# Context chunks rounded by feature halves, and a new order of queries, value weights, keys and maxima

**Profile.** One profiled execution on the slowest core, in us unless ns is written; L12 is line 12 of the kernel. 1 busy time (PEld: TensorE's weight loads), 2 busy tenths in 40 slices (PEclk: granted clock), 3 DMA queues, 4 the chain that ended last, 5 costly groups with the idle time before them and its releaser, 6 DMA issues.

```text
span 88.1 us, 2617 instructions; the slowest of 8 cores (86.7 to 88.1 us)
## 1 busy us (share of the span) xinstructions
PE 79.2 (90%) x1105; PEld 60.8 (69%) x1105; DVE 49.9 (57%) x105; ACT 39.4 (45%) x93; POOL 28.9 (33%) x51
## 2 busy tenths in 40 slices
PE   5978698996999999999999899999999999999950
PEld 1335566955889788999777798887784595578710
DVE  0072655957678430869768099945271644436820
ACT  5032799755233346392621855721276156313200
POOL 7000000099999003966660879510000200000000
PEclk9999999999999999999999999999999999999997
DMA  0989999999750000000000000000000000000001
GB/s 17 259 185 295 294 303 323 263 251 302 253 216 15 0 0 0 7 0 7 0 0 7 4 7 7 0 7 0 7 0 0 0 7 0 0 0 7 0 0 30
DMA packets 2716, 6.77 MB, mean 77 GB/s; under 512 B 328, under 2 KB 1168, under 8 KB 2576
## 3 DMA queue, kind: packets, MB, share of 16 engines
q1 hardware_dynamic: 2704, 6.60, 26.0%
HBM read 6.53 MB, written 0.07 MB: 75 GB/s over the span
## 4 chain that ended last, share of the span: by engine, by line
PE 64%; DVE 13%; DMA 9%; ACT 5%; issue 3%; SPq 2%; DVEq 0%
PE banks L487 11%; DMA raw<-ctx_dram 9%; PE banks L573 8%; PE banks L587 6%; PE banks L808 4%; PE banks L609 4%; DVE maxima L1034 4%; PE banks L569 4%; PE banks L641 3%; PE banks L423 2%; PE banks L539 2%; PE banks L526 2%; PE banks L723 2%; PE banks L473 2%; DVE k_lo L1019 2%
## 5 line engine op out<-in xcount | busy, mean ns | idle before, releaser
L405 POOL TENSOR_TENSOR p_sum<-probs 128x256 f32<-128x256 f32 x22 | 15.5, 733 | 13.3 <-ACT probs L904 11.5
L1034 DVE TENSOR_REDUCE maxima<-banks 128x2 f32<-128x896 f32 (+4 forms) x11 | 15.1, 1369 | 7.8 <-PE banks L539 5.2
L904 ACT ACTIVATE probs<-banks 128x512 f32<-128x512 f32 (+1 forms) x28 | 13.7, 570 | 11.8 <-PE banks L573 11.8
L573 PE MATMUL banks<-qb_lo,k_hi 64*128 64x256 f32 (+1 forms) x52 | 8.0, 277 | 0.0
L573 PE MATMUL banks<-qb_hi,k_lo 64*128 64x256 f32 (+1 forms) x52 | 8.0, 278 | 0.0
L573 PE MATMUL banks<-qb_hi,k_hi 64*128 64x256 f32 (+1 forms) x52 | 8.0, 277 | 0.0
L587 PE MATMUL banks<-probs,v 128*32 128x128 f32 (+1 forms) x208 | 7.5, 276 | 0.4 <-ACT probs L904 0.2
L487 PE MATMUL banks<-wv_hi,ctx_hi 128*128 128x256 f32 (+1 forms) x26 | 7.8, 300 | 0.0
L867 ACT ACTIVATE v<-banks 128x512 f32<-128x512 f32 (+1 forms) x7 | 4.0, 568 | 8.0 <-PE banks L487 7.9
L487 PE MATMUL banks<-wv_lo,ctx_hi 128*128 128x256 f32 (+1 forms) x26 | 7.3, 281 | 0.0
L487 PE MATMUL banks<-wv_hi,ctx_lo 128*128 128x256 f32 (+1 forms) x26 | 7.3, 280 | 0.0
(11 more groups left out here) (183 smaller groups left out, 168.1 us busy)
## 6 DMA issues: line engine op xcount, KB each, us to landing
ew<-expert_w_dram SPq DMA_DIRECT2D x1, 2048.0 KB, 15.4
raw<-ctx_dram SPq DMA_DIRECT2D x1, 450.0 KB, 9.3
raw<-ctx_dram SPq DMA_DIRECT2D x2, 224.0 KB, 5.8
raw<-ctx_dram SPq DMA_DIRECT2D x1, 448.0 KB, 7.9
lqkv<-l_wqkv_dram SPq DMA_DIRECT2D x1, 384.0 KB, 9.7
with_wk<-with_wk_dram SPq DMA_DIRECT2D x1, 264.5 KB, 3.6
raw<-ctx_dram SPq DMA_DIRECT2D x1, 256.0 KB, 4.0
wq<-wq_dram SPq DMA_DIRECT2D x1, 256.0 KB, 8.5
```

What stands on the lines that cost most here:

```text
L405: pool.tensor_tensor(p_sum[n // 2 % PS][w][:], at[:, 0], at[:, 1], ALU.add).then_inc(psum_ready, 1)
L573: ins = pe.matmul(s_banks(s)[w][0:r, j * 2 * P:(j + 1) * 2 * P], kk[half, c, t * P:t * P + r], qq[half, c].rearrange("p h q -> p (h q)"), ...
L904: act.activation(probs[s % PR][w][0:r, 0:n].rearrange("p t m -> p (t m)"), s_banks(s)[w][0:r, 0:n * 2 * P], ACT.Exp, scale=DH ** -0.5).the ...
L1034: dve.tensor_reduce(out, src[:, :, 0:at.stop - at.start], AX.X, ALU.max).then_inc(m_taken, 1)
```

**Starting point.**

| | before |
|---|---|
| time, median of 3 runs | 89.48 us (89.43 to 91.56) |
| the profiled execution's own time | 89.85 us |
| its span | 88.1 us (cores 86.7 to 88.1) |
| TensorE busy | 79.2 us, 90% of the span |
| VectorE busy | 49.9 us, 57% |
| ScalarE busy | 39.4 us, 45% |
| GpSimd busy | 28.9 us, 33% |
| DMA share of the chain that ended last | 9% |

**Computes.**

```python
# x: (8, 64, 256), ctx: (8, 1601, 256), 16 heads of 16 features
x = x + xattn(_layernorm(x), ctx, ctx, Wq, bq, Wk, bk, Wv, bv, Wo, bo)
x = x + attn(_layernorm(x), ...)      # two causal self-attentions over the 64 rows
x = x + ffn(_layernorm(x), ...)       # top-1 of 8 experts

# xattn
qh = split_heads(q @ Wq + bq)
kh = split_heads(k @ Wk + bk)
vh = split_heads(v @ Wv + bv)
attn = softmax(qh @ kh.T / sqrt(16))
return merge(attn @ vh) @ Wo + bo
```

**Patch.** Every chunk is rounded in two instructions, one for each feature half, on ScalarE and again on VectorE, with a semaphore step for each half; the third chunk (n = 2) is also loaded as two transfers, as the second was before. A key product takes its six terms in another order: both `ctx_hi` terms of the first half, both of the second, then the two `ctx_lo` terms. ScalarE reads out the queries and rounds the value weights ahead of the keys of chunks 2 and 3; GpSimd splits the value weights ahead of its key parts. In `FRONT` the maxima rounds move later, with two or three value tiles between two of them. In `SCORES` one P item moves behind two A items.

```diff
--- before.py
+++ after.py
@@ -101,13 +101,15 @@
 STEPS = [(c, k) for c in range(DC) for k in range(NK)]
 NS = len(STEPS)
 FRONT = [("K", 0, 0), ("K", 1, 0), ("K", 0, 1), ("K", 1, 1), ("K", 0, 2), ("X",), ("K", 1, 2), ("Q",), ("K", 0, 3),
-         ("M", 0, 0), ("K", 1, 3), ("M", 0, 1), ("V", 0), ("V", 1), ("V", 2), ("M", 0, 2), ("V", 3), ("V", 4), ("V", 5),
-         ("M", 0, 3), ("V", 6), ("V", 7), ("V", 8), ("SHIFT", 0), ("V", 9), ("M", 1, 0), ("V", 10), ("V", 11), ("V", 12)]
+         ("K", 1, 3), ("M", 0, 0), ("V", 0), ("V", 1), ("M", 0, 1), ("V", 2), ("V", 3), ("V", 4), ("M", 0, 2), ("V", 5),
+         ("V", 6), ("V", 7), ("M", 0, 3), ("V", 8), ("V", 9), ("V", 10), ("SHIFT", 0), ("V", 11), ("M", 1, 0), ("V", 12)]
+
+HALVED = (1, 2)
 
 
 SCORES = [("S", 0), ("S", 1), ("R", 0), ("P", 0), ("C",), ("R", 1), ("S", 2), ("S", 3), ("R", 2), ("P", 1), ("P", 2), ("A", 0),
           ("R", 3), ("S", 4), ("S", 5), ("R", 4), ("P", 3), ("P", 4), ("A", 1), ("A", 2), ("R", 5), ("S", 6), ("P", 5), ("A", 3),
-          ("A", 4), ("SHIFT", 1), ("P", 6), ("S", 7), ("S", 8), ("P", 7), ("A", 5), ("A", 6), ("S", 9), ("S", 10), ("P", 8),
+          ("A", 4), ("SHIFT", 1), ("P", 6), ("S", 7), ("S", 8), ("A", 5), ("A", 6), ("P", 7), ("S", 9), ("S", 10), ("P", 8),
           ("P", 9), ("S", 11), ("S", 12), ("A", 7), ("P", 10), ("P", 11), ("A", 8), ("A", 9), ("S", 13), ("A", 10),
           ("A", 11), ("A", 12), ("A", 13), ("B",), ("P", 12), ("P", 13)]
 KV_ITEMS = [i for i in FRONT if i[0] == "K" or (i[0] == "V" and i[1] % 2 == 0)]
@@ -222,7 +224,7 @@
 
         late_loaded = sem("late_loaded")
         x_loaded = sem("x_loaded")
-        half_loaded, half_ready = [sem(f"half_loaded{c}") for c in range(DC)], sem("half_ready")
+        half_loaded = {n: [sem(f"half_loaded{n}{c}") for c in range(DC)] for n in HALVED}
         wq_loaded, wk_loaded, wv_loaded = sem("wq_loaded"), sem("wk_loaded"), sem("wv_loaded")
         ctx_loaded = [sem(f"ctx_loaded{n}") for n in range(NCH)]
         bo_loaded, wo_loaded = sem("bo_loaded"), sem("wo_loaded")
@@ -311,14 +313,16 @@
             flat = lambda t: t[:].rearrange("p c n -> p (c n)")
 
             def load_context(n):
-                sp.dma_start(raw[:, DC * CUT[n]:DC * CUT[n + 1]], io[f"ctx{n}"]).then_inc(ctx_loaded[n], 16)
+                if n in HALVED:
+                    w = CUT[n + 1] - CUT[n]
+                    for c in range(DC):
+                        sp.dma_start(raw_chunk(n)[:, c], io[f"ctx{n}"][:, c * w:(c + 1) * w]).then_inc(half_loaded[n][c], 16)
+                else:
+                    sp.dma_start(raw[:, DC * CUT[n]:DC * CUT[n + 1]], io[f"ctx{n}"]).then_inc(ctx_loaded[n], 16)
 
             sp.dma_start(with_wk[:], io["with_wk"]).then_inc(wk_loaded, 16)
             load_context(0)
-            for c in range(DC):
-
-                sp.dma_start(raw_chunk(1)[:, c], io["ctx1"][:, c * (CUT[2] - CUT[1]):(c + 1) * (CUT[2] - CUT[1])]).then_inc(
-                    half_loaded[c], 16)
+            load_context(1)
             sp.dma_start(with_x[:], io["with_x"]).then_inc(x_loaded, 16)
             load_context(2)
             sp.dma_start(flat(wq), io["wq"]).then_inc(wq_loaded, 16)
@@ -370,10 +374,10 @@
                 pool.tensor_tensor(k_lo[:, 1, cols(n)], k_all[:, cols(n)], k_hi[:, 1, cols(n)].bitcast(F32),
                                    ALU.subtract).then_inc(klo_ready[1][n], 1)
 
+            pool.wait_ge(wvhi_ready, 1)
+            pool.tensor_tensor(wv_lo[:], wv[:], wv_hi[:].bitcast(F32), ALU.subtract).then_inc(wvlo_ready, 1)
             split_k(0)
             split_k(1)
-            pool.wait_ge(wvhi_ready, 1)
-            pool.tensor_tensor(wv_lo[:], wv[:], wv_hi[:].bitcast(F32), ALU.subtract).then_inc(wvlo_ready, 1)
             for c in range(DC):
                 pool.wait_ge(qlo_ready, c + 1)
                 by_heads(qb_lo, q_low[:, c], c).then_inc(qbl_ready, 1)
@@ -453,25 +457,23 @@
                         pe.wait_ge(v_ready, KV_ITEMS[i][1] // 2 + 1)
 
             def project_k(c, n):
-                if n == 1 and c == 0:
-                    pe.wait_ge(half_ready, 1)
-                else:
-                    pe.wait_ge(hi_ready, n + 1)
+                pe.wait_ge(hi_ready, DC * n + 1)
                 if n == 0 and c == 0:
                     pe.wait_ge(wkhi_ready, 1)
                 bank_taken(("K", c, n))
                 at = cols(n)
                 out = kv_bank(("K", c, n))[:, 0:at.stop - at.start]
-                for j, (w, s) in enumerate(((wk_hi, ctx_hi), (wk_lo, ctx_hi), (wk_hi, ctx_lo))):
-                    if j == 1 and c == 0 and n == 0:
+
+                terms = [(e, w, s) for e in range(DC) for w, s in ((wk_hi, ctx_hi), (wk_lo, ctx_hi))]
+                terms += [(e, wk_hi, ctx_lo) for e in range(DC)]
+                for i, (e, w, s) in enumerate(terms):
+                    if i == 1 and c == 0 and n == 0:
                         pe.wait_ge(wklo_ready, 1)
-                    if j == 2:
-                        pe.wait_ge(lo_ready, n + 1)
-                    for e in range(DC):
-                        if (c, n, j, e) == (0, 1, 0, 1):
-                            pe.wait_ge(hi_ready, n + 1)
-                        ins = pe.matmul(out, w[:, e, c * P:(c + 1) * P], s[:, e, at],
-                                        start=(j == 0 and e == 0), stop=(j == 2 and e == DC - 1))
+                    if i == 2:
+                        pe.wait_ge(hi_ready, DC * n + 2)
+                    if i >= 4:
+                        pe.wait_ge(lo_ready, DC * n + e + 1)
+                    ins = pe.matmul(out, w[:, e, c * P:(c + 1) * P], s[:, e, at], start=(i == 0), stop=(i == len(terms) - 1))
                 ins.then_inc(k_full, 1)
 
             def project_v(t):
@@ -835,13 +837,12 @@
             eps = lambda i, r: const(C_EPS + i, C_EPS + i + 1)[0:r]
 
             def split_hi(n):
-                if n == 1:
-                    for c in range(DC):
-                        act.wait_ge(half_loaded[c], 16)
-                        act.activation(ctx_hi[:, c, cols(n)], raw_chunk(n)[:, c], ACT.Copy).then_inc((half_ready, hi_ready)[c], 1)
-                else:
-                    act.wait_ge(ctx_loaded[n], 16)
-                    act.activation(ctx_hi[:, :, cols(n)], raw_chunk(n), ACT.Copy).then_inc(hi_ready, 1)
+                for c in range(DC):
+                    if n in HALVED:
+                        act.wait_ge(half_loaded[n][c], 16)
+                    else:
+                        act.wait_ge(ctx_loaded[n], 16)
+                    act.activation(ctx_hi[:, c, cols(n)], raw_chunk(n)[:, c], ACT.Copy).then_inc(hi_ready, 1)
 
             def keep_q():
                 act.wait_ge(q_full, 1)
@@ -870,26 +871,28 @@
             split_hi(0)
             split_hi(1)
             act.wait_ge(wk_loaded, 16)
-            for item in FRONT:
-                if item[0] == "K":
-                    keep_k_hi(*item[1:])
-                    if item == ("K", 1, 0):
-                        keep_k_all(0)
-                        split_hi(2)
-                        act.wait_ge(mv_ready, 1)
-                        inv_sqrt(x_scale[:], x_log[:], mv[0:NQ, 0, 1:2], x_scaled, 1.0, eps(0, NQ))
-                    elif item == ("K", 1, 1):
-                        keep_k_all(1)
-                        split_hi(3)
-                    elif item == ("K", 1, 3):
-                        keep_k_all(3)
-                elif item[0] == "Q":
-                    keep_q()
-                    keep_k_all(2)
-                    act.wait_ge(wv_loaded, 16)
-                    act.activation(wv_hi[:], wv[:], ACT.Copy).then_inc(wvhi_ready, 1)
-                elif item[0] == "V" and (item[1] % 2 or item[1] == NT - 1):
-                    keep_v(item[1] // 2)
+            keep_k_hi(0, 0)
+            keep_k_hi(1, 0)
+            keep_k_all(0)
+            split_hi(2)
+            act.wait_ge(mv_ready, 1)
+            inv_sqrt(x_scale[:], x_log[:], mv[0:NQ, 0, 1:2], x_scaled, 1.0, eps(0, NQ))
+            keep_k_hi(0, 1)
+            keep_k_hi(1, 1)
+            keep_k_all(1)
+            split_hi(3)
+
+            keep_q()
+            act.wait_ge(wv_loaded, 16)
+            act.activation(wv_hi[:], wv[:], ACT.Copy).then_inc(wvhi_ready, 1)
+            keep_k_hi(0, 2)
+            keep_k_hi(1, 2)
+            keep_k_all(2)
+            keep_k_hi(0, 3)
+            keep_k_hi(1, 3)
+            keep_k_all(3)
+            for j in range(NK):
+                keep_v(j)
             for s, (c, k) in enumerate(STEPS):
                 n, r = len(tiles(k)), rows(tiles(k)[0])
                 act.wait_ge(s_full, s + 1)
@@ -989,19 +992,10 @@
                                   ALU.subtract).then_inc(wo_centred, 1)
 
             def split_lo(n):
-                if n == 1:
-                    for c in range(DC):
-                        if c:
-                            dve.wait_ge(hi_ready, n + 1)
-                        else:
```

(57 more changed lines are left out.)

**Outcome.** Change in run time: -2.8%.

The changed kernel took 86.93 us (median of 4 runs, 86.79 to 87.16) against 89.54 us of the kernel before beside it. The ratio is 0.9715, with a 95% interval of 0.9682 to 0.9747: 2.3 to 2.8 us less. The ratio leaves out one slower run of the kernel before (91.56 us). The profiled execution took 86.82 us, with a span of 85.0 us on its slowest core (84.3 to 85.0 us), where the kernel before had 86.7 to 88.1 us. The granted clock was 0.987 to 1.0 on its cores and 0.992 to 1.0 in the execution before, so the clock does not explain the difference.

What follows compares the result with a forecast made beforehand. TensorE was taken to be short of operands, not speed, up to 21.11 us. Idle 1.6 us plus earlier start 0.4 us (2.0 us), perhaps 0.2 us for spacing, against perhaps 0.1 us for instructions: 87.4 us, range 86.4 to 88.9 us.

Steps and rivals of the forecast that it cites:

- TensorE is short of operands in the stretch up to the first value product: From 11.98 to 21.11 us TensorE, busy 7.80 of 9.13 us, lacks operands, not speed; savings there should reach the end.
- TensorE starts on the third chunk 0.3 to 0.5 us sooner: At the third chunk's rounding, TensorE can start on the first half while ScalarE rounds the second, 0.3 to 0.5 us sooner.
- the 0.41 us wait for its low half goes: After the third chunk's rounding, TensorE's 0.41 us wait for the chunk's low half was to disappear.
- the earlier start: On the third chunk, TensorE starting sooner was credited with 0.4 us, added to the 1.6 us idle to make 2.0 us.
- In the 9.13 us ahead of the first value tile 1.6 us are idle: From 11.98 to 21.11 us, key products, queries, transposes and two maxima rounds take 7.5 us, leaving 1.6 us idle.
- Wider spacing of the later maxima rounds may give 0.2 us: For the later maxima rounds on TensorE, wider spacing was claimed to give perhaps 0.2 us.
- The third chunk's second half may land 1 us late: In the third chunk's load, the second half lands about 1 us later than the whole, other loads slip: 90.4 us.
- More instructions on ScalarE and VectorE, perhaps 0.1 us: On ScalarE and VectorE, the added instructions were to cost perhaps 0.1 us against the gain.

**Why the prediction was right, and where it missed.**

The main cause of the 2.6 us is the new order of the work ahead of the value tiles, and in it above all the order in which ScalarE, VectorE and GpSimd read out. With the orders alone, chunks still rounded and loaded as before, the kernel took 87.76 us, a ratio of 0.981. With only the read-out orders put back the ratio was 0.999: nothing was left. There the transposes of x waited 0.5 us for the normalised x, which VectorE took behind a key's low part, and the first value product waited 1.4 us for the value weights' low part, which GpSimd took behind its key parts. With only TensorE's front order put back it was 0.977: most of the gain stayed. Rounding and loading by halves brought nothing alone (1.000, 0.9969 to 1.0031) and about 0.85 us on top of the orders (0.981 to 0.9715 of 89.5 us; by the intervals 0.5 to 1.2 us).

Four of the kernels round by halves and differ ahead of the scores only in the two orders. The mean time from the end of the third chunk's rounding to the first scores, in us:

| | TensorE's front order of before | TensorE's new front order |
|---|---|---|
| read-outs of before | 20.70 | 21.01 |
| new read-outs | 19.24 | 18.64 |

So the new read-outs are worth 1.46 us with TensorE's old order and 2.37 us with its new one. TensorE's new order costs 0.31 us with the old read-outs and brings 0.60 us with the new ones. Which of the three engines' read-outs does how much was not separated.

Point by point, each step of the prediction in short and what became of it:

- TensorE is short of operands in the stretch up to the first value product, and what is saved there reaches the end: right. In the changed kernel TensorE was busy 6.49 of 6.49 us there, and the first scores came 2.70 us sooner on the slowest core (29.94 for 32.64 us); the span fell by 3.1 us. In the mean of the eight cores it is 2.29 us up to the first scores and 2.65 us in the span.
- TensorE starts on the third chunk 0.3 to 0.5 us sooner, and the 0.41 us wait for its low half goes: as events both are right. TensorE took up the first half at 10.20 us, waited 0.70 us for the second and went on at 11.48 us, where it had started the chunk at 11.98 us; of the wait for the low half 0.16 us was left. What failed is the step from there to the sum, where the earlier start stood as a term of its own, 0.4 us. With the halves alone the transposes of x took it back, waiting 0.94 us instead of 0.33 us for VectorE, and from the end of the rounding to the first scores the kernel needed 20.70 us, as before. VectorE took the normalised x behind a key's low part, which waited for ScalarE's rounding of the whole chunk, so an earlier first half did not help. The change moved the normalised x ahead as well, and so the term cost the forecast nothing; that is luck, as the working does not make the term depend on it.
- In the 9.13 us ahead of the first value tile 1.6 us are idle: too small. The changed kernel's first value product starts at 17.90 us, and with the second maxima round that is no longer ahead of it (0.40 us) 18.30 us, 2.8 us under the 21.11 us. Of this the earlier start is 0.5 us, and the two first-half matmuls that now run ahead of it another 0.4 us; 1.9 us were idle. The term was low mainly because rows' durations, which overlap, were added up for the small items. From start to start, in the changed kernel, the queries' eight matmuls take 0.81 us (14.13 to 14.94 us) and not the 1.00 us of their row, the two maxima rounds 0.32 and 0.40 us and not 0.45 us each, and the transposes 0.26 us and not 0.3 us; that is 0.4 us too much work. The 1.33 us of a key product was sound: the three that follow the transposes take 1.32, 1.31 and 1.33 us from start to start, and the first about 1.5 us with its 0.16 us wait, 0.1 us more in all than was put in. The Trainium skill, "Perfetto Trace Analysis", section "Identifying the Most-Contended Engine", says that matmul busy time is no good measure of how close TensorE is to its roofline, because pipelined instructions look smaller in the trace. The trace agrees that it is no good measure, but here it errs the other way: the busy column gives 1.33 us idle of the 9.13 us, and 1.9 us were there to take.
- Wider spacing of the later maxima rounds may give 0.2 us: wrong source. From the first value product to the first scores the kernel took 11.53 us before and 12.04 us after, of which 0.40 us is the round that moved in: nothing gained, 0.1 us lost. The place of the second round, behind two value tiles, did count: its 0.77 us wait for the reduction of the first round is gone, and with all of TensorE's old front order put back the stretch to the first scores was 0.60 us longer.
- Left out of the sum: the move of one P item behind two A items among the scores. It weighs the values with what ScalarE's exponential of the step just scored gives. The move removed a 0.25 us wait for it and is worth 0.3 to 0.4 us: from the first scores to the end the kernel took 55.4 to 55.5 us in all kernels without the move and 55.1 us in all with it.
- The third chunk's second half may land 1 us late: it did not. It was rounded from 10.86 us on in the slowest core, against 10.97 us for the whole, and in the mean of the eight cores the rounding ended at 10.93 us for 11.16 us. With the third chunk loaded whole again the kernel took 0.3 us more, but the intervals overlap (0.9712 to 0.979 against 0.9682 to 0.9747).
- More instructions on ScalarE and VectorE, perhaps 0.1 us: the size fits what two halves back to back take over one whole, 0.09 us on ScalarE and 0.07 us on VectorE. What it cost the kernel was not measured by itself.

So the direction, the range and the mechanism of the gaps were right (87.4 us predicted, 86.93 us measured, within 86.4 to 88.9). The 0.5 us between the two come from the terms: the idle time was sized 0.3 us too small, the P item with its 0.3 to 0.4 us was missing, and the 0.2 us for wider spacing, which did not come, offset part of that by luck. The step that does not hold by itself is the credit to the halves, which brought something only together with the new orders.

**What to carry to other kernels.**

When several engines each work off a fixed list, a gap on the bottleneck is a chain through all their lists. Follow it beyond the first releaser (transposes, x, a key's low part, a key's high part, the rounding) before crediting a fix at one link: the part that looked like the main thing here was worth nothing until the lists were reordered, and TensorE's new list with the old read-outs brought nothing either (a ratio of 0.999, halves and the P item included). The lists of the other three engines were worth most.

To compare executions whose loads land at different times, measure from the landing, or from the first operation on it, on every core; in the kernel before, the stretch from the end of the rounding to the first scores was 20.68 to 20.71 us on all eight cores, while the first scores themselves came at 31.31 to 32.64 us. One execution can still have a core apart, as the 21.11 us among 20.62 to 20.74 us with the halves alone.

**What the runs showed of the hardware.**

Cutting an instruction in two was cheaper than the durations of single ones say. ScalarE's rounding of 896 columns took 0.96 us and that of 448 columns 0.58 us, so a fixed part of 0.20 us; but two of 448 columns back to back took 1.05 us, only 0.09 us more than one. On VectorE 896 columns took 1.09 us, 448 columns 0.63 us, and two back to back 1.16 us. The Trainium skill, "VectorE: DVE Perf Modes", section "The TRN2 errata — SBUF-src ops pay a fixed extra latency per instruction", gives ScalarE 224 cycles and a cycle for each element at 1.2 GHz from SBUF to SBUF, by which the two sizes are estimated at 0.93 and 0.56 us: the trace agrees for single instructions. It also says that many small tiles pay the fixed part each; back to back, the trace shows about half of it paid on ScalarE (0.09 of 0.20 us).
